# Ranking edges inside a tile on one Trainium2 core: ScalarE signs and one VectorE comparison in place of two VectorE passes

## The chip, the core and the metric

The kernel runs on one core of one Trainium2 chip. The metric is the device time of one execution in microseconds (us). The engines are TensorE (PE in the rows; PEld is its weight load), VectorE (DVE), ScalarE (ACT), GpSimd (POOL) and SyncE (SP, which here only issues transfers). Each runs its own list of instructions in order and waits on semaphores for the others.

## The reference, cut to what matters

The program is a graph network on 3125 nodes with 64 features and 53,125 edges: ten propagation steps, a weighted layer, three attention layers and a last layer with three steps, with normalisations between them. What matters here is how the edge list is made.

```python
_s = jax.random.randint(..., (25000,), 0, 3125)
_d = jax.random.randint(..., (25000,), 0, 3125)
_loop = jnp.arange(3125)
src = jnp.concatenate([_s, _d, _loop]); dst = jnp.concatenate([_d, _s, _loop])
_o = jnp.argsort(dst, stable=True)
src = src[_o]; dst = dst[_o]
...
agg = segment_sum((h * norm_src[:, None])[src], dst, num_segments=n)
```

The edges arrive sorted by their destination node. Every layer is a gather by source and a sum by destination.

## The kernel before, in words

**Buckets.** Nodes are cut into B = 25 blocks of 128. An edge belongs to the bucket (destination block, source block), with the key 25 times the destination block plus the source block. The kernel sends each edge's record to a free place in its bucket's table in DRAM, and later reads those tables back, one destination block at a time, to build matrices that PE multiplies with in all layers. To give every edge a place, it needs the edge's rank among the edges with the same key.

**Ranks.** The edges are read as T = 416 tiles of 128. `edges_in` (line 86) splits the node numbers and stores the keys as rows in DRAM (line 160, then line 128). `count_edges` gives, for each tile, how many edges of each bucket came before it, and also `g.chunks`: for each destination block, how many runs of 13 tiles must have been sent before all its edges are in place (lines 1890 to 1900). `send_and_build` (line 1942) then works in two stages that share one program block.

**Stage one, sending.** It takes 16 chunks of 26 tiles (loop at line 2078). SP loads the keys of a chunk, broadcast to all partitions, into one of two buffers (lines 2026 and 2027), and loads chunk q once the comparison has read chunk q-2. VectorE makes a one-hot of the destination blocks (`hot_t`, line 2084), compares every key of a tile with every other (`same`, line 2085) and multiplies the result by a triangle "later" (line 2088). PE sums down the columns with a column of ones, 26 products (line 2253), which gives the rank inside the tile, beside 26 products that look up what came before the tile (line 2248). VectorE then works out the edge's slot in nine small steps (lines 2092 to 2108), the last of which releases GpSimd. GpSimd issues one indirect DMA for each of the 416 tiles (line 2055), in order. After every 13 tiles, but only when it has issued six tiles of the next run, it raises `chunk_landed` by one (lines 2047 to 2060); for the last run it waits for the transfers themselves.

**Stage two, building.** VectorE's list goes on with 25 blocks of seven units each (line 2157). For each block, SP waits until block b-2 is through and until `chunk_landed` has reached `g.chunks[b]`, then loads the block's table (lines 2037 to 2040):

```python
                chunks = sp.value_load(g.chunks[0:1, b:b + 1], min_val=1, max_val=2 * NCH)
                sp.wait_ge(chunk_landed, chunks)
                sp.dma_start(g.recs[:, b % 2, :, :], table[:, b * J:(b + 1) * J, :]).then_inc(rec_in[b % 2], 16)
```

VectorE's `prepare(b)` waits for that load; its first instruction is line 2132. The units make one-hots on VectorE (line 2164), turn and multiply them on PE, and evacuate them on VectorE and ScalarE. ScalarE starts only in this stage, since it waits for all 16 chunks' slots (line 2213); in the last two blocks it also waits for all 32 counts of `chunk_landed` (line 2195). After the 25 blocks the propagation layers begin.

Of the kernel before, what the change touches and what calls it, by code (L numbers as in the profile page):

```python
# [5 lines left out]
ALU = mybir.AluOpType  # L6
ACT = mybir.ActivationFunctionType
AX = mybir.AxisListType
F32 = mybir.dt.float32
BF16 = mybir.dt.bfloat16  # L10
# [3 lines left out]
P = 128  # L14
# [12 lines left out]
def since(engine, sem, value):  # L27

    if not isinstance(value, int) or value > 0:
        engine.wait_ge(sem, value)  # L30
# [55 lines left out]
def edges_in(nc, g, S, tables, extra, prefix):  # L86

    R, NG, B = S.group_rows, S.groups, S.blocks
    with ExitStack() as ctx:
# [50 lines left out]
        @block.vector  # L140
        def _(dve):

            for rows in ends:
                nc.vector.memset(rows[:, last, :], -P).then_inc(padded, 1)
            for rows in (w_rows, ea_rows):
                nc.vector.memset(rows[:, last, :], 0.0).then_inc(padded, 1)
            if 3 not in extra:
                nc.vector.memset(g.rec[:, :, 3:4], 1.0)
            dve.wait_ge(s_in, 16 * 12)
            for k in range(2):  # L150
                flat = ends[k][:, :, :].rearrange("r j e -> r (j e)")
                nc.vector.tensor_scalar(blk_i[k][:, :], flat, 7, None, ALU.arith_shift_right).then_inc(own, 1)
                nc.vector.tensor_scalar(loc_i[k][:, :], flat, P - 1, None, ALU.bitwise_and).then_inc(own, 1)
            dve.wait_ge(own, 4)
            nc.vector.tensor_copy(src_f[:, :, :], ends[0][:, :, :])
            for k in range(2):
                nc.vector.tensor_copy(blk_f[k][:, :, :].rearrange("r j e -> r (j e)"), blk_i[k][:, :]).then_inc(own, 1)
                nc.vector.tensor_copy(loc_f[k][:, :, :].rearrange("r j e -> r (j e)"), loc_i[k][:, :]).then_inc(own, 1)
            dve.wait_ge(own, 8)
            nc.vector.scalar_tensor_tensor(  # L160
                out=key_f[:, :, :].rearrange("r j e -> r (j e)"), in0=blk_f[1][:, :, :].rearrange("r j e -> r (j e)"),
                scalar=float(B), in1=blk_f[0][:, :, :].rearrange("r j e -> r (j e)"), op0=ALU.mult, op1=ALU.add,
            ).then_inc(split, 1)
            for f, out in enumerate((g.src_blk[:, :], g.dst_blk[:, :], g.rec[:, :, 0], g.rec[:, :, 1], g.rec[:, :, 2],
                                     *(g.rec[:, :, k] for k in extra))):
                dve.wait_ge(s_turn, f + 1)
                nc.vector.tensor_copy(out, turned[:, f % 8, 0:S.in_tiles]).then_inc(taken, 1)
# [1755 lines left out]
class Send:  # L1923

    def __init__(self, S, sb):
        B, T, C2 = S.blocks, S.in_tiles, 2 * S.rank_half
        self.keys = sb("keys", [P, 2, C2 * P])
        self.blks = sb("blks", [B, 2, C2 * P])
        self.hot_t = sb("hot_turned", [B, 2, C2 * P], BF16)
        self.same = sb("same_key", [P, 2, C2, P], BF16)  # L1930
        self.ones = sb("ones", [P, 1], BF16)
        self.off = sb("no_edge", [P, T])
        self.tile_of = sb("tile_of", [P, T])
        self.to_extra = sb("to_extra", [P, T])
        self.picked = sb("picked", [P, C2, B])
        self.base = sb("base", [P, C2])
        self.place_i = sb("place_i", [P, 3, C2], I32)
        self.row_f = sb("row_f", [P, C2])
        self.extra_f = sb("extra_f", [P, C2])


def send_and_build(nc, g, S, edge_memory, counts_memory):
# [13 lines left out]
    with ExitStack() as ctx:  # L1956
# [10 lines left out]
        deg_ps, held_ps = ps("deg_ps", [P, 512]), ps("held_ps", [P, 512])  # L1967

        look_ps = [turn_ps.bitcast(F32), count_ps]
        key_col, later = weight_ps[:, 0, 0:T], weight_ps[:, 1, 0:P]  # L1970
        iota = held_ps[:, 0:P]
        w_at = lambda b, q, n: held_ps[:, P + b % 2 * 32 + 4 * q:P + b % 2 * 32 + 4 * q + n]
        keys_in = [sem("keys_in_even"), sem("keys_in_odd")]
        own = sem("send_setup_steps")
        hot_ready = sem("send_hot_ready")
        same_ready = sem("same_key_ready")
        ranked = sem("ranked")
        looked = sem("looked")
        taken = sem("look_taken")
        steps_done = sem("send_steps")  # L1980
# [38 lines left out]
        @block.sync  # L2019
        def _(sp):  # L2020
            for q in range(NCH):
                if q >= 2:
                    sp.wait_ge(hot_ready, q - 1)
                    sp.wait_ge(same_ready, q - 1)
                rows = slice(q * C2, (q + 1) * C2)
                sp.dma_start(s.blks[:, q % 2, :], g.blk_rows[rows, :].rearrange("t e -> (t e)").unsqueeze(0).broadcast_to([B, C2 * P])).then_inc(keys_in[q % 2], 16)
                sp.dma_start(s.keys[:, q % 2, :], g.key_rows[rows, :].rearrange("t e -> (t e)").unsqueeze(0).broadcast_to([P, C2 * P])).then_inc(keys_in[q % 2], 16)

            full = (B - 1) * P
            sp.wait_ge(x_zeroed, 1)  # L2030
            sp.dma_start(g.x[:, 0:B - 1, :], g.x_in[0:full, :].rearrange("(b p) d -> p b d", p=P)).then_inc(x_in, 16)
            sp.dma_start(g.x[0:S.last_rows, B - 1, :], g.x_in[full:S.n, :]).then_inc(x_in, 16)

            table = g.bucket_slots[:, :].rearrange("(p t) f -> p t f", p=P)
            for b in range(B):
                if b >= 2:
                    sp.wait_ge(weighed, (b - 1) * Q)
# [3 lines that stand above are left out]
            sp.wait_ge(x_in, 32)  # L2041
# [21 lines left out]
        @block.vector  # L2063
        def _(dve):
            nc.vector.memset(g.x[:, B - 1, :], 0.0).then_inc(x_zeroed, 1)
            nc.vector.tensor_scalar(later, g.iota_free[:, :], g.iota_part[:, 0:1], None, ALU.is_gt).then_inc(own, 1)
            nc.vector.memset(s.ones[:, :], 1.0)
            nc.vector.scalar_tensor_tensor(out=key_col, in0=g.dst_blk[:, :], scalar=float(B), in1=g.src_blk[:, :],
                                           op0=ALU.mult, op1=ALU.add).then_inc(own, 1)
            nc.vector.tensor_scalar(s.to_extra[:, :], g.src_blk[:, :], -1.0, float(B), ALU.mult, ALU.add).then_inc(own, 1)  # L2070
            dve.wait_ge(own, 3)
            nc.vector.tensor_scalar(s.off[:, :], key_col, 0.0, no_slot, ALU.is_lt, ALU.mult).then_inc(own, 1)
            nc.vector.tensor_tensor(s.tile_of[:, :], key_col, g.dst_blk[:, :], ALU.add).then_inc(own, 1)
            dve.wait_ge(own, 5)
# [3 lines left out]
            for q in range(NCH):  # L2078
# [3 lines left out]
                if q >= 2:  # L2082
                    dve.wait_ge(looked, q - 1)
                nc.vector.tensor_scalar(s.hot_t[:, h, :], s.blks[:, h, :], g.iota_part[0:B, 0:1], None, ALU.is_equal).then_inc(hot_ready, 1)
                nc.vector.tensor_tensor(s.same[:, h, :, :], s.keys[:, h, :].rearrange("p (t e) -> p t e", e=P),
                                        key_col[:, cols].unsqueeze(2).broadcast_to([P, C2, P]), ALU.is_equal).then_inc(same_ready, 1)
                dve.wait_ge(same_ready, q + 1)
                nc.vector.tensor_tensor(s.same[:, h, :, :], s.same[:, h, :, :], later.unsqueeze(1).broadcast_to([P, C2, P]),
                                        ALU.mult).then_inc(ranked, 1)
                dve.wait_ge(looked, q + 1)  # L2090
                for k in range(2):
                    nc.vector.tensor_tensor(s.picked[:, k * CH:(k + 1) * CH, :],
# [2 lines left out]
                dve.wait_ge(steps_done, q * NS + 2)  # L2095
                nc.vector.tensor_reduce(s.base[:, :], s.picked[:, :, :], AX.X, ALU.add).then_inc(steps_done, 1)
                dve.wait_ge(steps_done, q * NS + 3)
                nc.vector.tensor_tensor(s.place_i[:, 0, :].rearrange("p (k t) -> p k t", k=2), s.base[:, :].rearrange("p (k t) -> p k t", k=2),
                                        look_ps[h][:, :, CH * B:CH * B + CH], ALU.add).then_inc(taken, 1)
                dve.wait_ge(taken, q + 1)  # L2100
                nc.vector.tensor_scalar(s.place_i[:, 1, :], s.place_i[:, 0, :], 7, None, ALU.arith_shift_right)
                nc.vector.tensor_scalar(s.place_i[:, 2, :], s.place_i[:, 0, :], P - 1, None, ALU.bitwise_and).then_inc(steps_done, 1)
# [78 lines left out]
        def _(act):  # L2181
# [20 lines left out]
            def store(u, b, q):  # L2202
# [6 lines left out]
                if u % Q == Q - 1:  # L2209
                    act.wait_ge(hot_taken[0], b * (Q + 1) // 2 + 1)  # L2210
                    act.dma_start(g.attr_cols[b], g.attr_out[:, b % 2, :]).then_inc(attr_stored[b % 2], 16)

            act.wait_ge(indexed, NCH)
            for u, (b, q) in enumerate(units):
                act.wait_ge(hot, u + 1)
# [25 lines left out]
        def _(pe):  # L2241
            for q in range(NCH):
                h = q % 2
                pe.wait_ge(hot_ready, q + 1)
                if q >= 2:
                    pe.wait_ge(taken, q - 1)
                for j in range(C2):
                    nc.tensor.matmul(look_ps[h][:, j // CH, (j % CH) * B:(j % CH + 1) * B],
                                     s.hot_t[:, h, j * P:(j + 1) * P], g.counted[:, q * C2 + j, :], start=True, stop=True)
                pe.wait_ge(ranked, q + 1)  # L2250
                for j in range(C2):
                    at = CH * B + j % CH
                    mm = nc.tensor.matmul(look_ps[h][:, j // CH, at:at + 1], s.same[:, h, j, :], s.ones[:, :], start=True, stop=True)
                mm.then_inc(looked, 1)

            pe.wait_ge(ready, 2)
# [1404 lines left out]
```

## Time and profile before

| what | value |
|---|---|
| median of 3 runs | 2977.84 us (2976.91 to 2981.77) |
| the profiled execution | 2981.99 us |
| its span in the profile | 2978.7 us |
| busy: PE, DVE | 2433.1 us (82%), 2071.0 us (70%) |
| busy: ACT, POOL | 837.5 us (28%), 608.2 us (20%) |

The span is what the trace covers, from the first instruction to the last; the execution's own time is 3.3 us more. The page has five parts of use here: busy time of each engine, the span in 40 slices of 74.5 us with the busy tenths of each engine, groups of instructions by line, the chain of work that ended last, and DMA issues. The chain of this page reaches back only into the last layer, so the stage of the change has to be read from the timeline and from the waits of that stage.

### The profile page before, as it was taken

To read this page: it belongs to the slowest core of one execution; us is meant where nothing else is said; L and a number is where in the kernel's file an instruction comes from. 1 tells how busy PE (TensorE), PEld (TensorE's weight loads), DVE (VectorE), ACT (ScalarE), POOL (GpSimd) and SP (SyncE) were. 2 spreads that over 40 slices of the span, in tenths; PEclk is the share of its full clock that TensorE was granted. 3 is DMA by queue.
4 is the path that set the end of the run, shared out by engine and by line. 5 is a ranking of instruction groups with operands and counts; after the bars stand their busy time and mean duration, and the time that the engine had idled before them with its cause. 6 is when DMAs were issued, how large, how long until landed. Compare 5 with 4: busy or idle time off the path is not lost. (4 is left out here: it accounts for less than half of the span.)

```text
span 2978.7 us, 85138 instructions
## 1 busy us (share of the span) xinstructions
PE 2433.1 (82%) x31930; PEld 2178.5 (73%) x31931; DVE 2071.0 (70%) x5236; ACT 837.5 (28%) x2424; POOL 608.2 (20%) x1022
## 2 busy tenths in 40 slices
PE   2011388888799999976799999899998999987997
PEld 2011387888799999962599999899997999982443
DVE  6899899999644444431588888688887889883002
ACT  0000288888200000000333334334333343330000
POOL 0077777773000000000011111111112001000000
PEclk7555599999999999988799999899999999998998
DMA  1245366666200000038333335233332333328665
GB/s 50 74 151 164 117 215 231 227 226 228 74 2 2 2 2 2 2 149 359 132 132 113 120 130 196 87 123 130 130 109 100 132 130 130 130 78 364 283 259 211
DMA packets 119302, 409.16 MB, mean 137 GB/s; under 512 B 33004, under 2 KB 58408, under 8 KB 96808
## 3 DMA queue, kind: packets, MB, share of 16 engines
q1 hardware_dynamic: 48978, 312.82, 28.0%
q10 hardware_dynamic: 56806, 92.10, 8.6%
q0 software_dynamic: 13312, 1.30, 0.6%
q8 instruction: 151, 2.47, 0.4%
q14 instruction: 55, 0.45, 0.1%
HBM read 312.37 MB, written 93.79 MB: 136 GB/s over the span
## 5 line engine op out<-in xcount | busy, mean ns | idle before, releaser
L2906 PE MATMUL e_z_ps<-e_weighted_hot,e_edge 128*128 128x128 f32 x3900 | 555.3, 284 | 29.4 <-PE e_edge_ps L2892 15.7
L3109 DVE TENSOR_SCALAR e_weighted_hot<-iota_free,att_dst_loc,e_attention 128x128 f32<-128x128 f32 x1950 | 563.7, 350 | 0.5
L2886 PE MATMUL e_edge_ps<-e_node_parts,e_hot_in 128*128 128x128 bf16 (+1 forms) x5850 | 542.5, 221 | 10.3 <-POOLq L3075 10.3
L2906 PEld LDWEIGHTS e_z_ps<-e_weighted_hot,e_edge 128*128 128x128 f32 x3900 | 480.8, 193 | 40.9 <-issue 23.9
L2889 PE MATMUL e_edge_ps<-e_node_parts,e_hot_in 128*128 (+1 forms) x5850 | 492.4, 194 | 0.0
L2055 POOL DMA_INDIRECT bucket_slots<-sent_rec,sent_index x416 | 426.5, 1025 | 271.6 <-DVE sent_index L2108 145.1
L2886 PEld LDWEIGHTS e_edge_ps<-e_node_parts,e_hot_in 128*128 128x128 bf16 x5850 | 396.1, 99 | 20.6 <-POOLq L3075 11.7
L2981 ACT COPY e_edge<-e_edge_ps 128x256 f32<-128x256 f32 (+1 forms) x525 | 187.3, 357 | 720.0 <-DVE e_scored L3096 643.1
L2889 PEld LDWEIGHTS e_edge_ps<-e_node_parts,e_hot_in 128*128 128x128 bf16 x5850 | 359.0, 98 | 0.1
L2354 PE MATMUL chip_hop_ps<-fast_parts_even,counts_on_chip 128*128 128x192 bf16 x3125 | 262.6, 248 | 24.7 <-DVE fast_parts_even L2372 13.2
L2354 PEld LDWEIGHTS chip_hop_ps<-fast_parts_even,counts_on_chip 128*128 128x128 bf16 x3125 | 260.2, 98 | 27.1 <-issue 23.7
L3096 DVE SCALAR_TENSOR_TENSOR e_scored<-e_edge_ps,att_wa 128x256 f32<-128x256 f32 (+1 forms) x525 | 210.9, 402 | 83.0 <-PE e_edge_ps L2892 74.4
L2423 DVE TENSOR_REDUCE fast_hop_total<-chip_hop_ps 128x320 f32<-128x960 f32 x50 | 57.9, 1157 | 293.4 <-PE chip_hop_ps L2354 293.4
L2354 PE MATMUL chip_hop_ps<-fast_parts_odd,counts_on_chip 128*128 128x192 bf16 x3125 | 258.6, 246 | 0.0
L2354 PEld LDWEIGHTS chip_hop_ps<-fast_parts_odd,counts_on_chip 128*128 128x128 bf16 x3125 | 257.9, 98 | 0.0
L3101 DVE TENSOR_REDUCE e_logit<-e_scored 128x4 f32<-128x256 f32 (+1 forms) x525 | 210.4, 401 | 46.8
L2982 ACT ACTIVATE e_edge<-e_edge_ps 128x256 f32<-128x256 f32 (+1 forms) x525 | 196.9, 375 | 0.0
L2892 PE MATMUL e_edge_ps<-att_w_attr,e_attr_in 128*128 128x128 bf16 x1950 | 196.7, 221 | 0.0
L2164 DVE TENSOR_TENSOR build_hots<-build_held_ps,build_recs 128x1024 bf16<-128x1024 f32 x150 | 182.5, 1217 | 15.3 <-PE build_weight_ps L2295 15.3
L2295 PE MATMUL build_weight_ps<-build_src_w,build_dst_f 128*128 128x128 f32 x1200 | 185.1, 302 | 4.4 <-ACT build_dst_f L2219 3.5
L3049 POOL TENSOR_TENSOR e_newton<-e_inv 128x2 f32<-128x2 f32 (+1 forms) x117 | 22.8, 195 | 776.7 <-DVE e_inv L3142 762.7
L2295 PEld LDWEIGHTS build_weight_ps<-build_src_w,build_dst_f 128*128 128x128 f32 x1200 | 158.8, 207 | 6.2 <-ACT build_dst_f L2219 4.7
(329 smaller groups left out, 3241.5 us busy)
## 6 DMA issues: line engine op xcount, KB each, us to landing
e_hot_in<-hot_rows SPq DMA_DIRECT2D x75, 1664.0 KB, 6.6
last_rows<-weight_rows SPq DMA_DIRECT2D x32, 1600.0 KB, 16.2
by_weight_rows<-weight_rows SPq DMA_DIRECT2D x25, 1600.0 KB, 22.0
hot_rows<-build_hot_out ACTq DMA_DIRECT2D x150, 256.0 KB
weight_rows<-build_w_out ACTq DMA_DIRECT2D x150, 256.0 KB
last_early_rows<-weight_rows SPq DMA_DIRECT2D x21, 1600.0 KB, 17.8
send_keys<-key_rows SPq DMA_DIRECT2D x16, 1664.0 KB
e_attr_in<-attr_cols SPq DMA_DIRECT2D x75, 224.0 KB, 6.9
```

What stands on the lines that cost most here:

```text
L2055: nc.gpsimd.indirect_dma_start(out=g.bucket_slots[:, :], out_offset=bass.IndirectOffsetOnAxis(ap=g.index[:, c:c + 1], axis=0), in_=g.rec[: ...
L2295: mm = nc.tensor.matmul(weight_ps[:, u % 2, to * P:(to + 1) * P], dst_at(b, of)[:, t, :], src_at(b, of)[:, t, :], start=(k == 0), stop=(k ...
L2354: mm = nc.tensor.matmul(ps[:, place(m + (p + q) % 2 * 8)], counts[:, q * G + m, k * P:(k + 1) * P], parts[p][:, k, :, :].rearrange("p t d ...
L2886: nc.tensor.matmul(place[:, D:3 * D], hot_at(r, 0, j), of(j if j < B else b, k, slice(D, 3 * D)), start=(t % 2 == 0 and k == 0), stop=Fals ...
L2889: nc.tensor.matmul(place[:, D:2 * D], hot_at(r, 1, j), of(b, k, slice(0, D)), start=False, stop=False, skip_group_check=True)
L2892: mm = nc.tensor.matmul(edge_ps[:, s, t, 0:2 * D], attr_in[:, r, q * P:(q + 1) * P], w.attr[:, t, l, :], start=False, stop=(t % 2 == 1), s ...
L2906: mm = nc.tensor.matmul(z_ps[:, r, 0:P], edge[:, q, t, :], weighted[:, q, t, :], start=(q == 0 and t == 0), stop=(4 * q + t == J - 1))
L2981: nc.scalar.copy(edge[:, q, 0:k, 0:D], edge_ps[:, s, 0:k, 2 * D:3 * D])
L2982: nc.scalar.activation(edge[:, q, 0:k, D:2 * D], edge_ps[:, s, 0:k, 0:D], ACT.Relu).then_inc(edge_done, 1)
L3096: nc.vector.scalar_tensor_tensor(out=scored[:, s, 0:k, :], in0=edge_ps[:, s, 0:k, D:2 * D], scalar=0.0, in1=w.wa2[:, l, :].unsqueeze(1).br ...
L3101: nc.vector.tensor_reduce(logit[:, q, 0:k], scored[:, s, 0:k, :], AX.X, ALU.add).then_inc(scored_done, 1)
L3109: ins = nc.vector.tensor_scalar(weighted[:, q, t, :], g.iota_free[:, :], w.dst_loc[:, bass.ds(tile, 1)], att[:, q, t:t + 1], ALU.is_equal, ...
```

## The change

The key that goes to DRAM gets the edge's position in its tile added (128 times the key plus the position), so that no two edges of a tile share a number. ScalarE takes the sign of the difference of two places, tile by tile, with the negated place as its bias. VectorE makes one comparison, whether an edge's place lies at or beyond the next key. PE sums both, the signs with the weight 0.5 and the comparison with -1, into one column; 63.5 is added when VectorE reads it. The number that comes out is the same rank.

```diff
@@ edges_in, VectorE
-            ).then_inc(split, 1)
+            ).then_inc(split if prefix else own, 1)
+            if not prefix:
+                dve.wait_ge(own, 9)
+                nc.vector.scalar_tensor_tensor(out=key_f[:, :, :], in0=key_f[:, :, :], scalar=float(P),
+                                               in1=g.iota_free[0:R, :].unsqueeze(1).broadcast_to([R, NG, P]),
+                                               op0=ALU.mult, op1=ALU.add).then_inc(split, 1)
@@ send_and_build, SyncE, before the loads of chunk q
                     sp.wait_ge(hot_ready, q - 1)
-                    sp.wait_ge(same_ready, q - 1)
+                    sp.wait_ge(lower_ready, q - 1)
+                    sp.wait_ge(order_ready, q - 1)
@@ VectorE, before the loop
-            nc.vector.tensor_scalar(later, g.iota_free[:, :], g.iota_part[:, 0:1], None, ALU.is_gt).then_inc(own, 1)
-            nc.vector.memset(s.ones[:, :], 1.0)
+            nc.vector.memset(s.count[:, 0:1], -1.0)
+            nc.vector.memset(s.count[:, 1:2], 0.5).then_inc(own, 1)
...
+            nc.vector.tensor_scalar(s.negative[:, :], key_col, -float(P), g.iota_part[:, 0:1], ALU.mult, ALU.subtract).then_inc(places_ready, 1)
+            nc.vector.tensor_scalar(next_key, key_col, float(P), float(P), ALU.mult, ALU.add).then_inc(places_ready, 1)
@@ VectorE, in the loop over chunks
-                nc.vector.tensor_tensor(s.same[:, h, :, :], s.keys[:, h, :].rearrange("p (t e) -> p t e", e=P),
-                                        key_col[:, cols].unsqueeze(2).broadcast_to([P, C2, P]), ALU.is_equal).then_inc(same_ready, 1)
-                dve.wait_ge(same_ready, q + 1)
-                nc.vector.tensor_tensor(s.same[:, h, :, :], s.same[:, h, :, :], later.unsqueeze(1).broadcast_to([P, C2, P]),
-                                        ALU.mult).then_inc(ranked, 1)
+                dve.wait_ge(places_ready, 2)
+                nc.vector.tensor_tensor(s.lower[:, h, :, :], s.keys[:, h, :].rearrange("p (t e) -> p t e", e=P),
+                                        next_key[:, cols].unsqueeze(2).broadcast_to([P, C2, P]), ALU.is_ge).then_inc(lower_ready, 1)
...
-                nc.vector.tensor_tensor(s.place_i[:, 0, :]..., s.base[:, :]..., look_ps[h][:, :, CH * B:CH * B + CH], ALU.add)
+                nc.vector.scalar_tensor_tensor(out=s.place_i[:, 0, :]..., in0=look_ps[h][:, :, CH * B:CH * B + CH],
+                                               scalar=(P - 1) / 2.0, in1=s.base[:, :]..., op0=ALU.add, op1=ALU.add)
@@ ScalarE, ahead of its wait for all slots
+            act.wait_ge(places_ready, 2)
+            for q in range(NCH):
+                act.wait_ge(keys_in[q % 2], q // 2 * 32 + 32)
+                since(act, looked, q - 1)
+                for j in range(C2):
+                    sign = nc.scalar.activation(s.order[:, q % 2, j, :], s.keys[:, q % 2, j * P:(j + 1) * P], ACT.Sign,
+                                                bias=s.negative[:, q * C2 + j:q * C2 + j + 1])
+                sign.then_inc(order_ready, 1)
@@ TensorE
-                pe.wait_ge(ranked, q + 1)
+                pe.wait_ge(lower_ready, q + 1)
+                pe.wait_ge(order_ready, q + 1)
                 for j in range(C2):
                     at = CH * B + j % CH
-                    mm = nc.tensor.matmul(look_ps[h][:, j // CH, at:at + 1], s.same[:, h, j, :], s.ones[:, :], start=True, stop=True)
+                    nc.tensor.matmul(look_ps[h][:, j // CH, at:at + 1], s.lower[:, h, j, :], s.count[:, 0:1], start=True, stop=False)
+                    mm = nc.tensor.matmul(look_ps[h][:, j // CH, at:at + 1], s.order[:, h, j, :], s.count[:, 1:2], start=False, stop=True)
```

## Rows read from the trace of the kernel before

**Rows 1.** Page: busy tenths of VectorE and GpSimd, 40 slices of 74.5 us.

```profile
DVE  6899899999644444431588888688887889883002
...
POOL 0077777773000000000011111111112001000000
```

**Rows 2.** Groups by line and form in the sending stage, 137.7 to 344.6 us.

```profile
L2088 DVE TENSOR_TENSOR send_same_key<-send_same_key,build_weight_ps 128x3328 bf16<-128x3328 bf16 x16 | 57.9, 3621 | 0.6
L2085 DVE TENSOR_TENSOR send_same_key<-send_keys,build_weight_ps 128x3328 bf16<-128x3328 f32 x16 | 57.6, 3600 | 0.0
```

**Rows 3.** Timeline (start, us, engine): start of chunk 0, and chunk 1.

```profile
137.72 1.94 DVE L2084 TENSOR_SCALAR send_hot_turned<-send_blks,iota_part 25x3328 bf16<-25x3328 f32 x1 [6.23 <-DMA send_keys<-key_rows]
...
150.63 1.94 DVE L2084 TENSOR_SCALAR send_hot_turned<-send_blks,iota_part 25x3328 bf16<-25x3328 f32 x1
...
156.14 3.62 DVE L2088 TENSOR_TENSOR send_same_key<-send_same_key,build_weight_ps 128x3328 bf16<-128x3328 bf16 x1
...
159.82 0.85 PE L2253 MATMUL build_count_ps<-send_ones,send_same_key 128*128 128x1 bf16 x26 [6.32 <-DVE send_same_key L2088]
...
160.71 0.90 DVE L2092 TENSOR_TENSOR send_picked<-build_count_ps,src_hot 128x325 f32<-128x325 f32 x2 [0.95 <-PE build_count_ps L2253]
...
163.56 2.00 DVE L2084 TENSOR_SCALAR send_hot_turned<-send_blks,iota_part 25x3328 bf16<-25x3328 f32 x1
```

**Rows 4.** Waits of SyncE's queue, 310 to 800 us: total, times, longest.

```profile
SPq L2038 <- DVE build_src_w L2170: 369.0, 22, 40.8
...
SPq L2040 <- POOLq L2049: 0.2, 1, 0.2
```

**Rows 5.** Timeline of GpSimd: tile 0, one delayed tile, and tiles 408 and 415.

```profile
150.90 2.74 POOL L2055 DMA_INDIRECT bucket_slots<-sent_rec,sent_index  x1 [145.14 <-DVE sent_index L2108]
...
319.07 2.40 POOL L2055 DMA_INDIRECT bucket_slots<-sent_rec,sent_index  x1 [0.30 <-issue]
...
693.82 0.97 POOL L2055 DMA_INDIRECT bucket_slots<-sent_rec,sent_index  x1 [0.30 <-issue]
...
702.84 0.97 POOL L2055 DMA_INDIRECT bucket_slots<-sent_rec,sent_index  x1 [0.30 <-issue]
```

**Rows 6.** Timeline of VectorE: `prepare` of blocks 0, 19, 22 and 23.

```profile
347.07 0.21 DVE L2132 COPY build_held_ps<-build_recs 128x26 f32<-128x26 f32 x1
...
663.32 0.20 DVE L2132 COPY build_held_ps<-build_recs 128x26 f32<-128x26 f32 x1
...
712.78 0.20 DVE L2132 COPY build_held_ps<-build_recs 128x26 f32<-128x26 f32 x1
...
729.27 0.20 DVE L2132 COPY build_held_ps<-build_recs 128x26 f32<-128x26 f32 x1
```

**Rows 7.** Groups by form, whole span: three kinds of small ScalarE instruction (busy, mean ns).

```profile
L2982 ACT ACTIVATE e_edge<-e_edge_ps 128x256 f32<-128x256 f32 x450 | 175.6, 390 | 0.0
...
L2984 ACT ACTIVATE e_attention<-e_logit,att_ba 128x4 f32<-128x4 f32 x450 | 134.3, 298 | 0.0
...
L2982 ACT ACTIVATE e_edge<-e_edge_ps 128x128 f32<-128x128 f32 x75 | 21.3, 283 | 0.0
```

**Rows 8.** Timeline of ScalarE: its first instruction, and two short ones in a row.

```profile
349.89 1.28 ACT L2219 ACT_TABLE_LOAD   x1 [349.89 <-DVE build_hots_end L2164]
...
370.23 0.28 ACT L2196 CAST counts_on_chip<-build_count_ps 128x128 bf16<-128x128 f32 x1
370.38 0.29 ACT L2200 COPY build_w_out<-build_weight_ps 128x128 f32<-128x128 f32 x1
```

**Rows 9.** Timeline of VectorE in `edges_in`.

```profile
27.77 0.69 DVE L160 SCALAR_TENSOR_TENSOR key_f<-dst_blk_f,src_blk_f 104x512 f32<-104x512 f32 x1
```

**Rows 10.** Busy by stretch: 2 us at a key load; columns: length, PE, PEld, DVE, ACT, POOL, clock, DMA share, GB/s.

```profile
143.00:145.00 2.00, 0.00 (x0) 0.00 (x0) 1.97 (x2) 0.00 (x0) 0.00 (x0) 0.50 0.39 100
```

**Rows 11.** Page: an SP load of 224 KB, us from issue to landing.

```profile
e_attr_in<-attr_cols SPq DMA_DIRECT2D x75, 224.0 KB, 6.9
```

**Rows 12.** Busy by stretch: all of block 0's build.

```profile
347.07:364.84 17.77, 14.40 (x172) 13.69 (x173) 15.17 (x27) 12.13 (x22) 13.51 (x15) 0.75 0.31 103
```

More of the change, by code:

```diff
@@ L1929, in __init__ @@
         self.hot_t = sb("hot_turned", [B, 2, C2 * P], BF16)
-        self.same = sb("same_key", [P, 2, C2, P], BF16)
-        self.ones = sb("ones", [P, 1], BF16)
+        self.lower = sb("lower_key", [P, 2, C2, P], BF16)
+        self.order = sb("order_of_edges", [P, 2, C2, P], BF16)
+        self.count = sb("rank_columns", [P, 2], BF16)
+        self.negative = sb("negative_place", [P, T])
         self.off = sb("no_edge", [P, T])
@@ L1969, in send_and_build @@
         look_ps = [turn_ps.bitcast(F32), count_ps]
-        key_col, later = weight_ps[:, 0, 0:T], weight_ps[:, 1, 0:P]
+        next_key, key_col = weight_ps[:, 0, 0:T], weight_ps[:, 1, 0:T]
         iota = held_ps[:, 0:P]
@@ L1975, in send_and_build @@
         hot_ready = sem("send_hot_ready")
-        same_ready = sem("same_key_ready")
-        ranked = sem("ranked")
+        lower_ready = sem("lower_keys_ready")
+        order_ready = sem("order_ready")
+        places_ready = sem("places_ready")
         looked = sem("looked")
@@ L2097, in _ @@
                 dve.wait_ge(steps_done, q * NS + 3)
-                nc.vector.tensor_tensor(s.place_i[:, 0, :].rearrange("p (k t) -> p k t", k=2), s.base[:, :].rearrange("p (k t) -> p k t", k=2),
-                                        look_ps[h][:, :, CH * B:CH * B + CH], ALU.add).then_inc(taken, 1)
+                nc.vector.scalar_tensor_tensor(out=s.place_i[:, 0, :].rearrange("p (k t) -> p k t", k=2),
+                                               in0=look_ps[h][:, :, CH * B:CH * B + CH], scalar=(P - 1) / 2.0,
+                                               in1=s.base[:, :].rearrange("p (k t) -> p k t", k=2),
+                                               op0=ALU.add, op1=ALU.add).then_inc(taken, 1)
                 dve.wait_ge(taken, q + 1)
```

## The prediction

> **What bounds the kernel now.** I read the slices first. VectorE is at eight and nine tenths from slice 2 to slice 10, while GpSimd works steadily at seven tenths from slice 2 to slice 8 and fades in slice 9 [rows 1]. So two engines run side by side, and the question is which of them later work waits for.
>
> The groups of the sending stage give the object of the change: 16 comparisons of 3600 ns and 16 multiplications of 3621 ns [rows 2]. The timeline shows that VectorE sets the pace there. From one one-hot to the next are 12.93 us (150.63 to 163.56), and the only idle time in it is the 0.95 us in which it waits for 26 products [rows 3]. After 16 chunks `prepare` of block 0 starts at 347.07 [rows 6]. If nothing else counted, a shorter chunk would move all that follows.
>
> But GpSimd has a clock of its own. It starts at 150.90, needs 0.97 + 0.30 = 1.275 us for a tile, and issues tile 415 only at 702.84 [rows 5], long after VectorE has left the sending stage. A chunk of 26 tiles costs it over 33 us against VectorE's 12.93. So a faster VectorE doesn't make it finish earlier. And the build needs what it sends: SP may load a block's table only at its count of landed runs. The waits of SP's queue say how near that limit is now: it waited for GpSimd once, 0.2 us, and otherwise for VectorE, 369 us [rows 4]. The limit has slack before; I need its size.
>
> **The slack.** I counted the reference's own edges: 47,865 end in blocks 0 to 21, 50,035 in blocks 0 to 22, and 52,244 in blocks 0 to 23. A run is 13 x 128 = 1664 edges, so block 22 needs 50,035 / 1664 = 30.07, that is 31 runs: a twentieth of the block costs it a whole one. The 31st count comes when tile 13 x 31 + 5 = 408 has been issued, at 693.82 + 0.97 = 694.8 [rows 5]. To this comes the load of 78 KB. I take 3 us: 0.3 to issue, about 1 until data moves (a key load issued at 143.27 filled 0.39 of the 2 us from 143, so it began near 144.2) [rows 10], and an estimated 1.7 for the bytes and their receipt. Its ends are 1 us and the 6.9 us of a load of 224 KB [rows 11]. So block 22's table could have been there at 697.8, and `prepare` of block 22 ran at 712.78 [rows 6]: slack 15.0. The same sum for block 23 (32 runs, all tiles plus a landing of some 2 us: 705.8 + 3 = 708.8 against 729.27 [rows 6]) gives 20.5, and for block 19 (27 runs, tile 356, 59 tiles of 1.28 before the last: 628.3 + 3 against 663.32) gives 32. Block 22 is the neck.
>
> A rule of the Trainium skill, DMA: Bandwidth & Descriptors, section Anatomy of one DMA, puts a fixed 2.0 us on a DMA and bytes / 436e3 on top: 2.2 us for this load, and a saving larger by 0.8 us. No row here shows such a load alone.
>
> **The change, part by part.**
> - The multiplication goes: the products follow it at 159.82, and would follow the comparison, 3.64 us earlier (156.14 less 3.60 + 0.04) [rows 2, 3].
> - 26 more products: the 26 take 0.85 us [rows 3], so +0.85 on VectorE's wait. The constant added at the end of the sum costs nothing visible; the two more passes over 416 columns ahead of the loop lie in the 6.23 us wait for keys [rows 3].
> - A chunk thus takes 12.93 - 3.64 + 0.85 = 10.14 us.
> - The added pass over the keys in `edges_in` is like line 160's 0.69 us, plus 0.05 of wait, and nothing covers it: all behind moves by +0.74 [rows 9].
> - ScalarE. An ACTIVATE whose bias is a tile took 298 ns on 4 elements; 128 more elements cost 390 - 283 = 107 ns [rows 7]. So a Sign is 0.40 us, and since short ones in a row overlap by 0.13 (a start 0.15 after one of 0.28) [rows 8], 26 of them take about 26 x 0.28 = 7.4 us. That fits beside a chunk of 10.14. Bounds: 26 x 0.15 = 3.9 and 26 x 0.40 = 10.4. The buffers allow it: a key load took about 7 us from issue [rows 3, 10], and load and signs in turn make 14.4 us for every second chunk.
> - Only chunk 0 is different, since both engines start together and ScalarE first loads its table, 1.28 us [rows 8]: keys at 137.72 + 0.74 = 138.46, signs ready at 147.2, then 1.7 of products, 0.1 of waits and VectorE's tail of 2.85 (160.71 to 163.56) [rows 3]. GpSimd starts 0.3 later, at 152.1 against 150.90: +1.2. If ScalarE were done first it would be -2.0; with signs of 0.40 us it is +4.3.
> - GpSimd's pace. In the sending stage one tile in nine takes 2.40 us instead of 0.97 [rows 5], at each one-hot of line 2084. Nine tiles fill the chunk: 12.93 - 9 x 1.275 = 1.45 of delay. A chunk of 10.14 holds seven: 10.14 - 7 x 1.275 = 1.22. Fourteen chunks give -3.3. Between no delay and the one-hot's whole 1.94 the ends are -20 and +7.
>
> **The sum.** VectorE would reach block 0 at 0.74 + 16 x 2.79 less the late chunk 0 (about 3.3 us) = 40.6 us earlier, at 306.5. GpSimd reaches tile 408 at +1.2 - 3.3 = 2.1 earlier. So VectorE runs into the counts, first at block 19 and finally at block 22, whose table is ready at 694.8 - 2.1 + 3.0 = 695.7 instead of prepared at 712.78: 17.1 earlier. After this stall of some 16 us PE has been idle and its granted clock will be at 0.50 (the lower of its two levels, 1.2 GHz) as it is all through the sending stage [rows 10]; so it was at the start of block 0, which took 17.77 us at a mean of 0.75 [rows 12] where block 22 took 16.49 at present [rows 6]: +1.3. What is left is 15.8 us, and behind block 22 nothing is ahead of time. Block 23, due at 713.4, finds its table there (706.7), and so does ScalarE its 32 counts. Of 40.6 us gained on VectorE, 25 go back to the wait for GpSimd.
>
> The profiled execution took 2981.99, its span 2978.7; from it I get 2966.2, and from the median, which lies 4.15 lower, 2962.0. About 6 us (0.2%) is what a measurement here can tell from no change.
>
> **Rivals.**
> 1. The full gain: the landed runs never bind and the 40 us arrive, 2937.5. For it: SP hardly ever waited for GpSimd [rows 4]. Against it: GpSimd's rows and the count of edges leave 15 us of slack, and only a GpSimd that ends 25 us earlier opens it. Chance 0.05.
> 2. Slower, by ScalarE as the pace: if a Sign takes over 12.93 / 26 = 0.50 us, the sending stage becomes longer than before. At 0.60 us (half as long again as my price) chunk 0 is ready 9 us later still and each chunk lasts 15.6 us: 160 + 15 x 15.6 = 394 against 344.5, +50 us, 3028. The rows of ACTIVATE speak against it [rows 7]; that none reads f32 from SBUF with such a bias speaks for leaving it 0.05.
>    The Trainium skill, ScalarE: Activation LUTs, Rules for kernel authors, tells one to keep simple arithmetic on VectorE, up to three times as fast per element; here two engines share it, and the rule bites only where the signs end last.
>    Its section What ACT_TABLE_LOAD costs adds 1.38 us of drain to the load's 1.28; the row shows the next instruction at once after 1.28, and with the drain the sum would be 2963.4.
> 3. No measurable change: GpSimd starts 4 us late and keeps its present delay, and the load takes its 6.9: 712.78 - (694.8 + 4.3 + 6.9) - 1.3 = 5.5, 2972. Each is an end of its range, so 0.09.
>
> **Chances and range.** The forecast, a gain limited by tile 408, has 0.81; inside it the size varies with GpSimd's start (-2 to +4.3), its delays (-8 more is thinkable) and the load (1 to 6.9), which gives 2953 to 2971. That leaves out rivals 1 and 2 and most of 3. Faster 0.86 (forecast and rival 1), same 0.09, slower 0.05.
>
> **What would show it.** Chunks of 10.1 us; `prepare` of block 0 near 306; waits of SP's queue for GpSimd of about 25 us in all, the longest before block 22; GpSimd's last tile near 700.7; Sign near 0.40 us; `prepare` of block 22 near 696. I am wrong if GpSimd's last tile moves by over 5 us, if no wait for it appears, or if the layers after the build start at another distance from block 22 than now.

## The result, and the profile after

The changed kernel takes 2953.71 us (median of 4 runs, 2952.1 to 2955.22); the kernel before takes 2977.38 on the same chip (2976.61 to 2981.77). The ratio is 0.9917 with an interval of 0.99 to 0.9935: 19 to 30 us faster, 23.7 by the medians. The prediction had 2962.0, a gain of 15.8, and named a wait for GpSimd before block 22 as what eats the rest. The wait is there; the gain is half as large again as forecast.

The groups by form in the sending stage (busy us, mean ns, idle time ahead) show the exchange. One comparison is left on VectorE, as long as each of the two passes before [rows 2], and 416 signs have appeared on ScalarE:

```profile
L2097 DVE TENSOR_TENSOR send_lower_key<-send_keys,build_weight_ps 128x3328 bf16<-128x3328 f32 x16 | 57.6, 3601 | 0.0
...
L2229 ACT ACTIVATE send_order_of_edges<-send_keys,send_negative_place 128x128 bf16<-128x128 f32 x416 | 123.1, 386 | 32.4 <-DMA send_keys<-key_rows 32.4
```

The timeline (start, us, engine) of chunk 0, of a later chunk, and of GpSimd's first tile:

```profile
28.74 0.69 DVE L166 SCALAR_TENSOR_TENSOR key_f<-key_f,iota_free 104x512 f32<-104x512 f32 x1
...
139.12 1.28 ACT L2229 ACT_TABLE_LOAD   x1 [139.12 <-DMA send_keys<-key_rows]
139.15 1.94 DVE L2095 TENSOR_SCALAR send_hot_turned<-send_blks,iota_part 25x3328 bf16<-25x3328 f32 x1 [5.90 <-DMA send_keys<-key_rows]
...
149.83 0.90 DVE L2101 TENSOR_TENSOR send_picked<-build_turn_ps,src_hot 128x325 f32<-128x325 f32 x2 [5.21 <-PE build_turn_ps L2274]
...
152.95 2.74 POOL L2064 DMA_INDIRECT bucket_slots<-sent_rec,sent_index  x1 [147.19 <-DVE sent_index L2119]
...
192.59 1.97 DVE L2095 TENSOR_SCALAR send_hot_turned<-send_blks,iota_part 25x3328 bf16<-25x3328 f32 x1
192.64 2.05 POOL L2064 DMA_INDIRECT bucket_slots<-sent_rec,sent_index  x1 [0.30 <-issue]
...
198.51 7.70 ACT L2229 ACTIVATE send_order_of_edges<-send_keys,send_negative_place 128x128 bf16<-128x128 f32 x26 [2.73 <-DMA send_keys<-key_rows]
199.73 0.90 DVE L2101 TENSOR_TENSOR send_picked<-build_count_ps,src_hot 128x325 f32<-128x325 f32 x2 [1.64 <-PE build_count_ps L2274]
...
202.58 1.99 DVE L2095 TENSOR_SCALAR send_hot_turned<-send_blks,iota_part 25x3328 bf16<-25x3328 f32 x1
```

What to see: from one one-hot to the next are now 10.00 us (192.59 to 202.58) where 12.93 were [rows 3]; VectorE's wait for PE is 1.64 instead of 0.95, the price of 26 more products; 26 signs take 7.70 us and fit beside a chunk. In chunk 0 they don't: VectorE waits 5.21 us, since keys, table load and signs stand one behind the other. One-hot and tile at 192.6 show a hold on GpSimd: while the one-hot runs, that tile takes 2.05 us instead of 0.97, so 1.07 or 1.08 us are lost.

The timeline of `prepare` tells the rest, for blocks 0, 19, 20, 22, 23 and 24, with the idle time ahead of each in brackets:

```profile
305.08 0.20 DVE L2143 COPY build_held_ps<-build_recs 128x26 f32<-128x26 f32 x1
...
621.80 0.21 DVE L2143 COPY build_held_ps<-build_recs 128x26 f32<-128x26 f32 x1 [6.95 <-DMA build_recs<-bucket_slots]
...
640.58 0.20 DVE L2143 COPY build_held_ps<-build_recs 128x26 f32<-128x26 f32 x1 [2.12 <-DMA build_recs<-bucket_slots]
...
688.09 0.21 DVE L2143 COPY build_held_ps<-build_recs 128x26 f32<-128x26 f32 x1 [14.40 <-DMA build_recs<-bucket_slots]
...
705.40 0.20 DVE L2143 COPY build_held_ps<-build_recs 128x26 f32<-128x26 f32 x1
...
721.79 0.20 DVE L2143 COPY build_held_ps<-build_recs 128x26 f32<-128x26 f32 x1
```

Block 0 starts 42.0 us earlier than at 347.07 [rows 6]. In this execution VectorE then waits for records 6.95, 2.12 and 14.40 us, 23.5 together, and block 22 starts 24.7 earlier than at 712.78. Block 24 starts 23.3 earlier, and so does the first instruction of the layers (744.6 against 767.8, 23.2). That is the gain of the medians. SP's queue (total, times, longest, 250 to 800 us) says the same from its side; before, the second line was 0.2 us, once [rows 4]:

```profile
SPq L2047 <- DVE build_src_w L2181: 290.1, 21, 30.0
...
SPq L2049 <- POOLq L2058: 104.1, 8, 27.8
```

Its 104.1 us are more than the 23.5 because SP asks for a table well ahead of VectorE's need. How near the neck is, the same timeline shows from 683 us on: tile 402, the issue of block 22's load, tile 408 and tile 415.

```profile
683.78 0.97 POOL L2064 DMA_INDIRECT bucket_slots<-sent_rec,sent_index  x1 [0.30 <-issue]
...
685.96 0.32 SPq L2049 DMA_DIRECT2D build_recs<-bucket_slots  x1
...
691.47 0.97 POOL L2064 DMA_INDIRECT bucket_slots<-sent_rec,sent_index  x1 [0.30 <-issue]
...
700.40 0.97 POOL L2064 DMA_INDIRECT bucket_slots<-sent_rec,sent_index  x1 [0.30 <-issue]
```

Here a step of the prediction falls. Block 22 needs 31 runs, and the 31st count was put behind the issue of tile 408. But SP issues the load at 685.96, 5.5 us before the record of tile 408 begins. What it does follow is tile 402 = 13 x 31 - 1, the last tile of run 31: its record ends at 684.75, and 1.21 us later the load is issued. VectorE uses the table at 688.09, 2.13 us after the issue; the Trainium skill, DMA: Bandwidth & Descriptors, section Anatomy of one DMA, fits a fixed 2.0 us plus bytes / 436e3 to a DMA that GpSimd issues, which gives an estimate of 2.2 us for 78 KB. This load is issued by SP; its 2.13 us lie close to that.

The wait also leaves PE idle. The row of the stretch before block 22 (columns as in rows 10) shows no PE work and a granted clock of 0.50, the lower level; from 698 to 702 us it is 1.00 again:

```profile
680.00:686.00 6.00, 0.00 (x0) 0.00 (x0) 0.00 (x0) 0.00 (x0) 4.78 (x5) 0.50 0.03 3
```

The profiled spans differ by more than 23.2: 2978.7 before, 2948.4 after, 30.3. The other 7 us arise in the layers, which the change doesn't touch. The profiled execution of before took 4.1 us more than its median and that of after 1.6 less, which is 5.8 of the 7. This execution also had the granted clock at full in the first stages (a mean of 0.959, against 0.909 in another execution of the same kernel, whose span is 2950.0), and executions of one kernel lie up to 11 us apart. The working below therefore goes by the distances up to block 24 and by medians.

### The profile page after: what moved, and what is told of

Read it like the earlier page. It is cut to its first block and busy times, and to the rows that moved or that the text cites. A ratio compares the mean times of both kernels' runs of the same rounds, so it can differ in the third digit from the quotient of the medians.

```text
span 2948.4 us, 86405 instructions
## 1 busy us (share of the span) xinstructions
PE 2434.6 (83%) x32346; PEld 2182.1 (74%) x32347; DVE 2015.8 (68%) x5223; ACT 961.7 (33%) x2840; POOL 604.2 (20%) x1022
## 5 line engine op out<-in xcount | busy, mean ns | idle before, releaser
L2927 PE MATMUL e_z_ps<-e_weighted_hot,e_edge 128*128 128x128 f32 x3900 | 554.9, 284 | 29.4 <-PE e_edge_ps L2913 15.6
L2927 PEld LDWEIGHTS e_z_ps<-e_weighted_hot,e_edge 128*128 128x128 f32 x3900 | 480.4, 193 | 40.9 <-issue 23.7
## 6 DMA issues: line engine op xcount, KB each, us to landing
last_rows<-weight_rows SPq DMA_DIRECT2D x32, 1600.0 KB, 16.2
by_weight_rows<-weight_rows SPq DMA_DIRECT2D x25, 1600.0 KB, 22.2
```

The lines of the kernel that those rows point to most:

```text
L2927: mm = nc.tensor.matmul(z_ps[:, r, 0:P], edge[:, q, t, :], weighted[:, q, t, :], start=(q == 0 and t == 0), stop=(4 * q + t == J - 1))
```

## The experiments

Theory: the last wait is for the landing of run 31, so the gain is the slack that this landing had before, 22 us, less the restart of the clock. Rivals: the count is given as the code has it, behind tile 408; or VectorE's path decides after all. The kernel before ran beside each group of experiments, with medians of 2980.82, 2979.45 and 2981.18; ratios are against it.

**again**: the changed kernel unchanged, as the base for the others.

> The changed kernel once more, as the base of the other runs of this call. Both theories: 2953 to 2954 us, 23.7 us under the kernel before; prepare of block 22 near 688, GpSimd's last tile near 700.4.

Measured 2954.82 (ratio 0.9915, 0.9898 to 0.9931). Block 22 in its timeline:

```profile
688.85 0.21 DVE L2143 COPY build_held_ps<-build_recs 128x26 f32<-128x26 f32 x1 [14.70 <-DMA build_recs<-bucket_slots]
```

Block 0 stands at 305.08 again, GpSimd's last tile at 700.95 and block 22 at 688.85: these places repeat within 1 us, and so do the medians. What lies between does not. Here the waits before blocks 19 and 20 are missing, and all waits up to block 22 come to 15.2 us instead of 23.5, since the building itself took 368.6 us instead of 359.5 (block 0 to block 22, less the waits). Whether VectorE builds slower or faster, it meets block 22 at the same time, as something that waits for another engine must.

**count_at_11**: the count is raised six tiles later in GpSimd's program.

```
-                    if c % CH == 5 and c >= CH:
+                    if c % CH == 11 and c >= CH:
```

> Changed kernel; a run's count is raised behind tile 11 of the next run instead of tile 5. Theory A (GpSimd's list runs some six tiles ahead of the transfers that the trace shows, so that at tile 5 the count waits only for the landing of the run itself): with 11 the list is six tiles later, so the count of block 22 comes 6 x 1.28 = 7.7 us later less the 1.2 us of landing that it now waits for: prepare of block 22 at +5 to +8, time +5 to +8 us. Theory B (the count was never tied to GpSimd's list, and block 22 needs only 30 counts, 13 tiles earlier): 30 counts with 11 come 6 tiles later than at 5, also +7.7, but the load of block 22 would start behind the issue of tile 401 and not behind tile 408.

Measured 2951.94 (0.9902, 0.9886 to 0.9919): no later. The timeline of this kernel holds tile 402, the load of block 22, and tile 414, behind which the program now raises the count:

```profile
682.98 0.97 POOL L2064 DMA_INDIRECT bucket_slots<-sent_rec,sent_index  x1 [0.30 <-issue]
...
685.17 0.32 SPq L2049 DMA_DIRECT2D build_recs<-bucket_slots  x1
...
698.31 0.97 POOL L2064 DMA_INDIRECT bucket_slots<-sent_rec,sent_index  x1 [0.30 <-issue]
```

Yet the load goes out 13.1 us before the record of tile 414 begins, and again about 1.2 us after tile 402's record ends (682.98 + 0.97 + 1.22). So GpSimd's instruction list is more than ten tiles ahead of the transfers that the trace records, and the count depends on the landing alone. The other theory, that block 22 needs only 30 counts, is out too: run 30 ended 13 tiles, or 16.6 us, before tile 402, and the load would have gone out by then. The expectation missed, and with it the step of the prediction.

**count_at_0**: the opposite, the count one tile behind its run.

```
-                    if c % CH == 5 and c >= CH:
+                    if c % CH == 0 and c >= CH:
```

> Changed kernel; a run's count is waited for and raised right behind its own last tile (behind tile 0 of the next run). Theory A2 (GpSimd's list runs over ten tiles ahead of its records, and the count always waits for the landing of the run): now the list stands still at every run until the last transfer has landed, so GpSimd idles for the landing, 1.2 to 2.5 us, 31 times: its last tile 35 to 75 us later and the time up by as much. If the list does not run ahead at all, an idle time of 1.2 us or less each.

Measured 2994.77 (1.0057, 1.004 to 1.0073). With the wait for the landing that close, GpSimd stands still at each run. Two tiles in a row of this kernel, 390 and 391; the second is held until run 30, whose last tile is 389, has landed:

```profile
707.70 0.97 POOL L2064 DMA_INDIRECT bucket_slots<-sent_rec,sent_index  x1 [0.30 <-issue]
709.91 0.97 POOL L2064 DMA_INDIRECT bucket_slots<-sent_rec,sent_index  x1 [1.24 <-DMA bucket_slots<-sent_rec,sent_index]
```

This pause of 1.24 us isn't the landing by itself: tile 390 was issued in between, so tile 391 starts 2.51 us after the record of tile 389 ended, and the pause holds the rest of the landing and GpSimd's new start. The 31 pauses of this kind last 0.65 to 4.08 us, 1.55 in the mean; beyond the usual 0.30 they add up to 38.7 us, which is most of what follows. Block 22's load goes out at 726.14, again 1.22 us after the record of tile 402 ended (724.92). The last tile comes 40.5 us later than in the changed kernel, block 22 at 728.21 (+40.1), and the median rises by 40.0 over **again**. What delays GpSimd's end delays the kernel in full.

**pad_stage_two**: 14.4 us of extra comparisons on VectorE between sending stage and build.

```
+            for r in range(4):
+                nc.vector.tensor_tensor(s.lower[:, 0, :, :], s.keys[:, 0, :].rearrange("p (t e) -> p t e", e=P),
+                                        next_key[:, 0:C2].unsqueeze(2).broadcast_to([P, C2, P]), ALU.is_ge).then_inc(padding, 1)
+                dve.wait_ge(padding, r + 1)
```

> Changed kernel with four extra comparisons (14.4 us) on VectorE between the last chunk and the build. Theory A (what counts is GpSimd): the waits before blocks 19, 20 and 22 (23.5 us) take it up, prepare of block 22 stays at 688, time within 1.5 us of the changed kernel. Rival (VectorE's work still sets the end): +14.4 us.

**before_pad**: the same four passes in the kernel before.

> Kernel before with the same four extra comparisons (14.4 us) on VectorE between the last chunk and the build. Theory A (VectorE sets block 22 there): +14.4 us, prepare of block 22 at 727, where the changed kernel took the same work for nothing.

**pad_stage_two** measured 2954.06 (0.9911), no longer than **again**; **before_pad** measured 2993.25 (1.0058, 1.0041 to 1.0075), 13.8 over the median of the kernel before beside it. Blocks 0 and 22 in the timeline of **pad_stage_two**:

```profile
319.37 0.21 DVE L2149 COPY build_held_ps<-build_recs 128x26 f32<-128x26 f32 x1
...
688.05 0.21 DVE L2149 COPY build_held_ps<-build_recs 128x26 f32<-128x26 f32 x1 [6.52 <-DMA build_recs<-bucket_slots]
```

and block 22 in that of **before_pad**:

```profile
725.49 0.20 DVE L2138 COPY build_held_ps<-build_recs 128x26 f32<-128x26 f32 x1
```

In the changed kernel block 0 slips by 14.3 us and block 22 by nothing; its wait shrinks from 14.40 to 6.52, and those before blocks 19 and 20 are gone. In the kernel before block 22 slips by 12.7, with no wait. So the change moved the bound from VectorE to the landing of run 31.

**late_pool**: GpSimd in the changed kernel starts one chunk later.

```
-                pool.wait_ge(indexed, q + 1)
+                pool.wait_ge(indexed, max(q + 1, 2))
```

> Changed kernel; GpSimd starts its first tile only when chunk 1 is ranked too, 10.0 us later, VectorE's list untouched. It misses one of the 15 one-hots that hold it up (1.07 us). Theory A (GpSimd's transfers set block 22): GpSimd's last tile, prepare of block 22 and the time all 8 to 9.5 us later, about 2962.5. Rival (VectorE sets the end, the waits are filled by other work): no change.

Measured 2962.53 (0.9953, 0.9936 to 0.997), 8.8 over the changed kernel. Tile 0 and block 22:

```profile
162.51 2.74 POOL L2064 DMA_INDIRECT bucket_slots<-sent_rec,sent_index  x1 [156.74 <-DVE sent_index L2119]
...
696.47 0.21 DVE L2143 COPY build_held_ps<-build_recs 128x26 f32<-128x26 f32 x1 [14.14 <-DMA build_recs<-bucket_slots]
```

A start 9.6 us later gives a last tile at 709.02 (+8.6) and block 22 at +8.4; nothing absorbs it.

**before_late_pool**: the same in the kernel before, with GpSimd held three chunks. This measures the slack itself.

```
-                pool.wait_ge(indexed, q + 1)
+                pool.wait_ge(indexed, max(q + 1, 4))
```

> Kernel before; GpSimd starts its first tile only when chunk 3 is ranked, 3 x 12.93 = 38.8 us later, and misses three held tiles (4.4 us): its transfers are 34.4 us later. This measures the slack of the kernel before at block 22. Corrected theory (the load of block 22 starts at the landing of tile 402, 687.4, and takes 2.1 us: slack 712.8 - 689.5 = 23.3): time +11 us against the kernel before, a wait of some 11 us before block 22. The prediction's own count (tile 408, 3 us, slack 15.0): +19.4 us.

Measured 2995.02 (1.006, 1.0043 to 1.0077), 15.6 over the kernel before beside it. Tile 0, block 22 and tile 415:

```profile
189.75 2.74 POOL L2055 DMA_INDIRECT bucket_slots<-sent_rec,sent_index  x1 [183.98 <-DVE sent_index L2108]
...
725.50 0.20 DVE L2132 COPY build_held_ps<-build_recs 128x26 f32<-128x26 f32 x1 [10.61 <-DMA build_recs<-bucket_slots]
...
737.80 0.97 POOL L2055 DMA_INDIRECT bucket_slots<-sent_rec,sent_index  x1 [0.30 <-issue]
```

GpSimd is 34.96 us later than at 702.84 [rows 5], block 22 only 12.7 later than at 712.78 [rows 6]: the slack was 34.96 - 12.7 = 22.2 us. The prediction had 15.0. The time itself rose by 15.6, between the 11 and the 19.4 that were expected, because another 2.7 us come up between blocks 22 and 24: the granted clock was at 0.50 when block 22 began, and VectorE waits 0.89 before block 23. From the trace of before, with the place of the count put right, the same comes out: tile 402 ended at 687.13, plus 1.21 and 2.13 is 690.5, and 712.78 - 690.5 = 22.3. Here is that tile in the timeline of the kernel before:

```profile
686.16 0.97 POOL L2055 DMA_INDIRECT bucket_slots<-sent_rec,sent_index  x1 [0.30 <-issue]
```

**fewer_sends** and **before_few**: changed kernel and kernel before with GpSimd's limit taken away. They leave out the transfers of the last 104 tiles and the waits for their landing and raise the counts all the same, so the edges of these tiles are missing from the output.

```
+                if (k + 1) * CH <= 312:
+                    pool.wait_ge(sent[k % 2], (k // 2 + 1) * 16 * CH)
...
+                    if c < 312:
+                        nc.gpsimd.indirect_dma_start(
```

> Changed kernel without the transfers of the last 104 tiles, the counts raised all the same; their edges are missing from the output. Theory A (the rest of VectorE's gain is lost in waits for GpSimd): no waits in prepare, all of it arrives: prepare of block 24 at 305 + 24 x 16.2 = 694 to 700 instead of 721.8, time 22 to 28 us lower, 2926 to 2932. Rival (the gain is lost to slower building or to contention, and the waits only stand where it would be lost anyway): time within 5 us of the changed kernel.

> Kernel before without the transfers of the last 104 tiles, counts raised all the same (their edges are missing from the output). Theory A: nothing waits for GpSimd in the kernel before, so the time is the same within 2 us, and the 22 to 24 us that the same edit gave in the changed kernel are the part of the gain that waits took there. Rival (less GpSimd and DMA traffic makes building or the layers faster by itself): lower by 10 us or more.

**fewer_sends** measured 2930.89 (0.9833, 0.9817 to 0.9849), **before_few** 2975.65 (0.9992, 0.9982 to 1.0002). Block 22 in both, the changed kernel first:

```profile
668.23 0.20 DVE L2145 COPY build_held_ps<-build_recs 128x26 f32<-128x26 f32 x1
```

```profile
707.69 0.20 DVE L2134 COPY build_held_ps<-build_recs 128x26 f32<-128x26 f32 x1
```

Without the limit the change is worth 2975.65 - 2930.89 = 44.8 us, and with it 23.7 to 26: some 20 us of what VectorE gained don't arrive. Taking the limit away gives the changed kernel 23.9 us (from **again**), and the kernel before little: its time moves by less than its interval. Block 22 starts 5.1 us earlier there, but 2.4 of them had come up by block 13, while GpSimd was still sending. From block 0 to block 22, less the waits, **before_few** takes 360.4 us and the kernel before 365.7; the changed kernel took 359.5 and 368.6 in two executions, so a quicker build without GpSimd's transfers is not shown.

**table_early**: one tiny Sign ahead of ScalarE's waits, so that its table is there when the keys land.

```
+            nc.scalar.activation(s.warm[:, :], g.iota_part[:, :], ACT.Sign)
             act.wait_ge(places_ready, 2)
```

> Changed kernel; ScalarE takes the sign of one column first, so that its table is loaded before the keys land. Theory A: chunk 0 is ready 1.3 us earlier, GpSimd starts at 151.6 instead of 152.95, and prepare of block 22 and the time fall by 1.3 us (seen in the trace, within the noise of the runs). Rival (chunk 0 is not limited by ScalarE): GpSimd's start unchanged.

Measured 2949.84 (0.9901, 0.9885 to 0.9918). Signs, tile 0 and block 22:

```profile
138.33 7.70 ACT L2231 ACTIVATE send_order_of_edges<-send_keys,send_negative_place 128x128 bf16<-128x128 f32 x26 [7.91 <-DMA send_keys<-key_rows]
...
150.86 2.74 POOL L2065 DMA_INDIRECT bucket_slots<-sent_rec,sent_index  x1 [145.10 <-DVE sent_index L2120]
...
685.64 0.21 DVE L2144 COPY build_held_ps<-build_recs 128x26 f32<-128x26 f32 x1 [15.37 <-DMA build_recs<-bucket_slots]
```

The signs begin as the keys land. GpSimd starts 2.09 us earlier than at 152.95: 1.28 is the table load, the rest (0.81) is that this execution's keys landed 0.79 earlier. Block 22 starts 2.45 earlier, and the medians differ by 5.0 from **again** and 3.9 from the first measurement, with intervals that overlap. The trace shows the mechanism; the 1.3 us expected of it can't be told from noise in the time.

**blocks_in_bf16**: the block numbers that the one-hot reads are stored and loaded as bf16 (whole numbers up to 24), so that the one-hot reads half the bytes.

```
-        self.blks = sb("blks", [B, 2, C2 * P])
+        self.blks = sb("blks", [B, 2, C2 * P], BF16)
...
+                nc.vector.tensor_copy(blk_b[:, :, :].rearrange("r j e -> r (j e)"), blk_i[1][:, :])
```

> Changed kernel; the rows of destination blocks are stored and loaded in bf16, so that the one-hot that holds GpSimd up reads half the bytes. If the one-hot takes 1.0 us instead of 1.94, each of 14 chunks holds GpSimd up by less. Theory A: GpSimd's pace decides, so the time falls by 14 x (0.5 to 1.0) less 0.3 for the added cast = 7 to 13 us, while VectorE's own 15 us shorter stage give nothing more. Rival (the holds do not add up on the path): no change. If the one-hot stays at 1.94 us: no change, and nothing is told.

Measured 2936.88 (0.9854, 0.9838 to 0.9871), 18 under **again** and faster than both kernels. The group of its one-hots (mean ns), which took 1.94 to 2.00 us each [rows 3]:

```profile
L2100 DVE TENSOR_SCALAR send_hot_turned<-send_blks,iota_part 25x3328 bf16<-25x3328 bf16 x15 | 16.6, 1105 | 0.5
```

and its timeline: tile 0, a one-hot with the tile that it delays, block 22 and tile 415.

```profile
150.00 1.87 POOL L2069 DMA_INDIRECT bucket_slots<-sent_rec,sent_index  x1 [144.24 <-DVE sent_index L2124]
...
167.95 1.11 DVE L2100 TENSOR_SCALAR send_hot_turned<-send_blks,iota_part 25x3328 bf16<-25x3328 bf16 x1
...
168.01 1.18 POOL L2069 DMA_INDIRECT bucket_slots<-sent_rec,sent_index  x1 [0.30 <-issue]
...
671.79 0.20 DVE L2148 COPY build_held_ps<-build_recs 128x26 f32<-128x26 f32 x1 [15.46 <-DMA build_recs<-bucket_slots]
...
684.16 0.97 POOL L2069 DMA_INDIRECT bucket_slots<-sent_rec,sent_index  x1 [0.30 <-issue]
```

The delayed tile takes 1.18 us instead of 2.05, so a hold is 0.21 instead of 1.07. Fourteen of them give 12.0 us, a start 2.95 earlier adds to that (the keys land 2.9 earlier; 0.8 of it since the loads were issued that much earlier in this execution), and tile 0, which also runs beside a one-hot, takes 1.87 us instead of 2.74: 15.8 together. Measured are 16.2 at the last tile and 16.3 at block 22. The 7 to 13 us expected were too few, since the hold all but vanished and the earlier start was not in the sum. Less than a tenth of a chunk's VectorE work, on an engine that is not the bound, is worth some 16 us in the trace, since each one-hot stops the engine that is.

**blocks_in_bf16_table_early**: both together.

> Both edits together: the sum of the two, 8 to 14 us under the changed kernel, 2940 to 2946 us.

Measured 2937.34 (0.9855, 0.9839 to 0.9871), no lower than **blocks_in_bf16** alone. GpSimd starts at 148.62 (1.38 earlier than in **blocks_in_bf16**), block 22 at 670.40 (1.39 earlier): the table load shows in the trace and is lost in the medians.

## Why the prediction was right in its direction and too small

Right, with what it measured:
- VectorE's side. Chunk 10.00 us (10.14 said), comparison alone 3.60, block 0 at 305.08 (306.5 said). The sign cost 386 ns and 26 of them 7.70 us (0.40 and 7.4 said), so ScalarE sets the pace in chunk 0 alone. That rules out the second rival.
- The pass over the keys at line 166 took 0.69 us (0.74 with its wait said). The chunk 0 step was short by 0.85: GpSimd started 2.05 later, not 1.2, partly because the keys landed later (139.12 against 138.46 said) and the signs took 0.3 more.
- The table load took 1.28 us and the first sign followed at once; the variant with a drain, which would have made the gain smaller, is not what the trace shows.
- GpSimd. Its holds shrank with the shorter chunk, from 1.45 to 1.07 (1.22 said), and its last tile came 2.4 us earlier (2.1 said), at 700.40 (700.7 said). The first rival, which needed a GpSimd far earlier, is out, and the third, which needed it late, too.
- The mechanism. VectorE runs into the counts, with the longest wait before block 22, and PE's granted clock is at 0.50 when that block begins. The waits for records were 23.5 us in this execution (about 25 said) and 15.2 in that of **again**. Blocks 22 and 23 together took 33.70 us instead of 32.29, +1.4, of which block 22 has 0.8 (+1.3 said for it alone); in **again** they took 33.07, +0.8. So the size of the restart is right only roughly.

Wrong: the step "The 31st count comes when tile 13 x 31 + 5 = 408 has been issued, at 693.82 + 0.97 = 694.8", and with it the slack of 15.0. The code does raise the count behind tile 408, but a place in the code is not a time in the trace: GpSimd's list had passed that place before, and the raise waited only for the landing of run 31, whose last tile is 402. **count_at_11** moved the place by six tiles and the time by nothing; **before_late_pool** measured the slack as 22.2. Against the prediction's 17.1 earlier for block 22:
- the count: 694.8 less 688.34 (tile 402's end 687.13 + 1.21), 6.45 us;
- the load: 3.0 taken, 2.13 measured, 0.87 us, the value nearer its low end;
- GpSimd: 2.4 for 2.1, 0.3 us.

Together 7.6, and 17.1 + 7.6 = 24.7, the 712.78 - 688.09 of the trace. Less the 1.4 of blocks 22 and 23 that is 23.3, against medians of 23.7.

The prediction also gave block 23 room: due at 713.4, its table at 706.7. In the trace of after its load is issued at 702.86, so with the same 2.13 us its table is there at about 705.0, and VectorE uses it at 705.40. Only some 0.4 us are left, and in **count_at_11** and **pad_stage_two** VectorE waits 1.08 and 1.95 before block 23. The landing of the last run is almost as near a limit as that of run 31.

That 2953.71 still lies between 2953 and 2971 is luck: the range was made from GpSimd's start, its delays and the load, and held the place of the count fixed. Its own ends, 3.2 + 8 + 2.0 us below 2962.0, would have reached 2949. Two slips in the working change nothing: 26 x 0.28 is 7.3, and the full gain of 40.6 gives 2937.2.

What stays open: why the building takes 359.5 us in one execution and 368.6 in another of the same kernel, and the 1 us or so of the layers' 7 that the scatter of the two profiled executions leaves. Neither moves block 22.

## What to carry to other kernels

Where an engine issues transfers and raises counts for them, date a count by the landing of its last transfer, not by where the raise stands in the program; the slack that a neighbour has is this landing against the first use, and it is worth a run that delays the neighbour by more than the slack. When an engine off the path becomes the bound, look for what the engine that was just relieved still does to it: here a one-hot of 1.9 us on VectorE held up GpSimd by 1.07 us each, and halving its input gave 18 us on top of the 24 of the change itself.

## What the runs showed of the hardware that was not expected

- GpSimd's instruction list runs far ahead of the transfers it has started: a count behind tile 414 came 13.1 us before that tile's record, at 1.275 us a tile more than ten tiles ahead.
- At run 31 SP issued the load that waits for the landing 1.21 us after the last scatter's record ended, and 1.22 in **count_at_11** and **count_at_0**. That is not a constant of all runs: in **count_at_0**, where GpSimd waits for each landing, its pauses last 0.65 to 4.08 us.
- VectorE's one-hot (reading f32 from SBUF with a scalar) holds GpSimd's next tile; the comparison of 3.60 us, one of whose inputs lies in PSUM, doesn't. The hold was 1.45 us at a chunk of 12.93, 1.07 at 10.00, and 0.21 with the one-hot cut to 1.1 us. The Trainium skill, SBUF — State Buffer, section Who interferes with whom, has such an operation, in its fast two-port modes, take a port pair that GpSimd needs for its descriptors, for the instruction's length, and lets a tensor_tensor with one SBUF input pass; these holds agree with that.
